# Edge transfers issued two iterations ahead, and the output tile's channels issued ahead of ScalarE's copy, in a graph layer's edge loop

**Profiler page.** How to read it: one execution, slowest core, us unless ns; L and a number is a source line. 1 busy time by engine, 2 the same in 40 slices (tenths; PEclk the granted TensorE clock), 3 DMA queues, 4 the chain that set the end, 5 groups by cost and what they waited for, 6 DMA issues and landing times.

```text
span 1058.1 us, 36828 instructions
## 1 busy us (share of the span) xinstructions
PE 913.0 (86%) x10544; PEld 606.7 (57%) x10544; DVE 774.4 (73%) x2320; ACT 418.0 (40%) x1195; POOL 784.3 (74%) x827
## 2 busy tenths in 40 slices
PE   8888989889888888888888889888888898889887
PEld 7555656555556555555565556555555565555555
DVE  6677777777777777777777777777777777777776
ACT  5334343434343434343434343434343434343433
POOL 5777777777777777777777777777777777777773
PEclk9899998999999999999999999999999989999999
DMA  8344443434343434344434343434443433443441
GB/s 247 105 102 110 103 111 101 110 102 110 102 110 102 110 102 110 102 110 102 110 102 110 102 110 102 110 102 110 103 109 103 109 103 109 103 110 103 110 103 40
DMA packets 127349, 114.23 MB, mean 108 GB/s; under 512 B 59714, under 2 KB 105996, under 8 KB 127340
## 3 DMA queue, kind: packets, MB, share of 16 engines
q0 software_dynamic: 38688, 66.08, 24.2%
q1 hardware_dynamic: 60204, 31.91, 11.4%
q10 hardware_dynamic: 28448, 16.13, 5.1%
HBM read 107.12 MB, written 6.92 MB: 108 GB/s over the span
## 4 chain that ended last, share of the span: by engine, by line
POOL 30%; issue 27%; DMA 17%; DVE 12%; PE 7%; DVEq 4%; POOLq 1%; SPq 0%; ACTq 0%; ACT 0%
POOL arena L483 30%; DMA arena<-h_table,index 14%; DVE arena L790 6%; DVE arena L781 3%; PE bank L1086 2%; DMA xa_t<-xa_dram 2%; PE bank L1122 2%; DVEq L329 1%; PE bank L1060 1%; DVEq L348 1%; DVE newton L874 1%; DVEq L776 1%; DVEq L906 1%; DVE rel L934 0%; PE bank L1034 0%
## 5 line engine op out<-in xcount | busy, mean ns | idle before, releaser
L483 POOL DMA_INDIRECT arena<-h_table,index x806 | 771.4, 957 | 256.7 <-issue 222.9
L1086 PE MATMUL bank<-arena,selector 128*32 128x192 f32 (+2 forms) x6448 | 360.9, 331 | 27.5 <-DVE arena L790 25.7
L790 DVE TENSOR_TENSOR arena<-bank,arena 128x288 f32<-128x288 f32 x806 | 332.3, 448 | 0.0
L781 DVE TENSOR_TENSOR arena<-bank,arena 128x256 f32<-128x256 f32 x461 | 179.9, 390 | 184.5 <-DMA arena<-h_table,index 170.3
L1086 PEld LDWEIGHTS bank<-arena,selector 128*32 128x32 f32 x6448 | 235.5, 110 | 88.7 <-DVE arena L790 56.8
L1060 PE MATMUL bank<-weights,hidden 64*128 64x224 f32 x1614 | 228.9, 397 | 0.2 <-DVE arena L790 0.2
L1060 PEld LDWEIGHTS bank<-weights,hidden 64*128 64x128 f32 x1614 | 143.9, 196 | 116.4 <-issue 111.0
L1047 PE MATMUL bank<-edges,weights 128*128 128x512 f32 x232 | 128.2, 637 | 69.9 <-DMA edges<-edges_dram 67.3
L818 DVE TENSOR_TENSOR selector<-arena,attr 128x512 f32<-128x512 f32 x174 | 135.4, 778 | 13.6 <-PE bank L1086 8.6
L538 ACT ACTIVATE hidden<-bank 128x512 f32<-128x512 f32 x116 | 63.1, 544 | 154.2 <-PE bank L1047 152.0
L569 ACT ACTIVATE acc_t<-acc_k 128x512 f32 x57 | 35.9, 630 | 167.0 <-DVE acc_c L839 163.9
(11 more groups left out here) (109 smaller groups left out, 532.6 us busy)
## 6 DMA issues: line engine op xcount, KB each, us to landing
edges<-edges_dram SPq DMA_DIRECT2D x58, 256.0 KB, 2.7
arena<-h_table,index POOLq DMA_INDIRECT x806
edges<-edges_dram SPq DMA_DIRECT2D x58, 192.0 KB
rows_in<-rows_dram ACTq DMA_DIRECT2D x57, 80.5 KB
out_dram<-normed ACTq DMA_DIRECT2D x57, 80.0 KB
xa_t<-xa_dram ACTq DMA_DIRECT2D x57, 64.0 KB
index<-src_dram SPq DMA_DIRECT2D x174, 2.0 KB
attr<-attr_dram SPq DMA_DIRECT2D x58, 28.0 KB
```

The costliest lines, as they stand in the source:

```text
L483: pool.indirect_dma_start(out=gathered[:, j, :], out_offset=None, in_=table, in_offset=bass.IndirectOffsetOnAxis(ap=index[g // 2][:, col:c ...
L781: nc.vector.tensor_tensor(products[:, g, 0:n, AT_ES:].rearrange("p t (a c) -> p t a c", a=2)[:, :, :, 0:S_CH], wv[:, :, 0:2 * S_CH].rearra ...
L790: last = nc.vector.tensor_tensor(bass.AP(arena, products_at + (2 * g + k) * PROD, [[ARENA, P], [KIND_STEP, 3], [V_CH, 3], [1, V_CH]]), kin ...
L1086: last = nc.tensor.matmul(sums_ps[ab][c * WINDOW:(c + 1) * WINDOW, to:to + count * length], selector[:, j * P + c * WINDOW:j * P + (c + 1) ...
```

**Old kernel.**

| what | value |
|---|---|
| time, median of 3 runs | 1062.59 us (1061.94 to 1064.09) |
| profiled execution, and its span | 1059.92 us, 1058.1 us |
| busy: TensorE, weight loads | 913.0 us (86%), 606.7 us (57%) |
| busy: VectorE, ScalarE, GpSimd | 774.4 us (73%), 418.0 us (40%), 784.3 us (74%) |
| granted TensorE clock, 500 to 535 us | 1.00 |
| chain that ended last | GpSimd 30%, issue 27%, DMA 17%, VectorE 12%, TensorE 7% |

**Computes.**

```python
hid = silu(edge_scalars @ fc_w1 * _inv(R))          # edges x 64
w = hid @ fc_w2 * _inv(FC_HID)                      # edges x 224
es, ev = h_s[edge_src], h_v[edge_src]               # gather of 160 numbers per edge
m = products of w, es, ev and edge_attr             # m_s1, m_s2, m_v1, m_v2, m_v3
agg = segment_sum(m, edge_dst) * inv_nn             # per node
pre = s_or_v @ sc_w + agg @ lin2_w                  # per node, then gates
x = layernorm(x + gated)
```

**Patch.** The sync engine loads the `edges` of the iteration after next: the second pair's are issued ahead of the loop, and inside it the two halves move from the head of the iteration to behind the second and the third index transfer, under waits for TensorE's reading of the next iteration's half. The loop's last iteration so issues one load that no work uses, and its landing is awaited behind the store of the previous tile. ScalarE's queue issues `xa_t` before `stage_sums`; `rows_in` stays behind it.

```diff
+                def edges_of_next(it, half, pair):
+                    sp.wait_ge(s_hid_mm, it * 2 + (half + 1))
+                    load_edges(half, pair)
+
+                sp.reg_mov(next_tile_reg, 0)
+                to_next_pass()
+                after = pair_of(sp, pair_reg)
+                for half in range(len(HALVES)):
+                    edges_of_next(1, half, after)
                 with sp.Fori(0, iterations(sp)):
                     it = sp.snap(reg, min_val=1, max_val=pairs * max_passes)
-                    v, j = pair_of(sp, pair_reg), pass_of(sp, pass_reg)
-                    tile_of(sp, tile_reg, first_tile_of(sp, v), j)
-                    advance(sp, pair_reg, pass_reg, step_reg, v, j)
-                    following = pair_of(sp, pair_reg)
-                    for half in range(len(HALVES)):
-                        sp.wait_ge(s_hid_mm, it * 2 + (half + 1))
-                        load_edges(half, following)
+                    sp.reg_mov(index_reg, pair_reg)
+                    following = pair_of(sp, index_reg)
+                    to_next_pass()
+                    after = pair_of(sp, pair_reg)
                     for q in range(len(INDEX_COLS)):
                         sp.wait_ge(s_prod, it * NG + 2 * (q + 1))
                         load_index(q, following)
...
+                        if q in (1, 2):
+                            edges_of_next(it + 1, q - 1, after)
                     sp.reg_add(reg, reg, 1)
...
+                for half in range(len(HALVES)):
+                    sp.wait_ge(s_edges[half], loaded)
...
-            def load_rows(it, tile):
+            def load_channels(it, tile):
 
                 act.wait_ge(s_fin, it + 1)
                 act.dma_start(xa_t[:, :], xa_d[:, bass.ds(tile * P, P)]).then_inc(s_xa_rows, 16)
+
+            def load_rows(it, tile):
+
                 act.wait_ge(s_yv, it + 1)
                 act.dma_start(rows_in[:, :], rows_d[bass.ds(tile * P, P), :]).then_inc(s_rows, 16)
...
+                    load_channels(it, tile)
                     stage_sums(it, tile)
                     load_rows(it, tile)
```

More of the change, by code:

```diff
@@ L407, in _ @@
                     sp.register("sync_pass") as pass_reg, sp.register("sync_step") as step_reg, \
-                    sp.register("sync_tile") as tile_reg, sp.register("stored") as stored_reg:
+                    sp.register("sync_tile") as tile_reg, sp.register("next_tile") as next_tile_reg, \
+                    sp.register("index_pair") as index_reg, sp.register("stored") as stored_reg, \
+                    sp.register("loaded") as loaded_reg:
                 sp.reg_mov(reg, 1)
@@ L412, in _, with to_next_pass @@
                 sp.reg_mov(pass_reg, 0)
+                def to_next_pass():
+                    v, j = pair_of(sp, pair_reg), pass_of(sp, pass_reg)
+                    sp.reg_mov(tile_reg, next_tile_reg)
+                    tile_of(sp, next_tile_reg, first_tile_of(sp, v), j)
+                    advance(sp, pair_reg, pass_reg, step_reg, v, j)
+                def edges_of_next(it, half, pair):
[6 more added lines that the diff above has]
+                    edges_of_next(1, half, after)
                 with sp.Fori(0, iterations(sp)):
                     it = sp.snap(reg, min_val=1, max_val=pairs * max_passes)
-                    v, j = pair_of(sp, pair_reg), pass_of(sp, pass_reg)
-                    tile_of(sp, tile_reg, first_tile_of(sp, v), j)
-                    advance(sp, pair_reg, pass_reg, step_reg, v, j)
-                    following = pair_of(sp, pair_reg)
-                    for half in range(len(HALVES)):
-                        sp.wait_ge(s_hid_mm, it * 2 + (half + 1))
-                        load_edges(half, following)
+                    sp.reg_mov(index_reg, pair_reg)
+                    following = pair_of(sp, index_reg)
+                    to_next_pass()
+                    after = pair_of(sp, pair_reg)
                     for q in range(len(INDEX_COLS)):
@@ L434, in _ @@
                 sp.reg_mul(stored_reg, reg, 16)
+                sp.reg_add(loaded_reg, stored_reg, 16)
                 stored = sp.snap(stored_reg, min_val=16, max_val=16 * (pairs * max_passes + 1))
+                loaded = sp.snap(loaded_reg, min_val=32, max_val=16 * (pairs * max_passes + 2))
                 previous = sp.snap(tile_reg, min_val=0, max_val=LIMIT - 1)
```

**Predicted.** The prediction took GpSimd's 806 gathers, one every 1.26 us, to bound the kernel. It counted nothing inside the loop and 0.8 us saved at the end: 1062.6 - 0.8 = 1061.8 us, within 1058.8 to 1064.2 us.

**After the run.** About level: a run takes 0.45% less time than it did.

On the chip of the times before, the changed kernel takes 1057.87 us (median of 6 runs, 1057.36 to 1059.02) against 1062.49 us (6 runs, 1061.94 to 1064.09). The ratio is 0.9955, 95% interval 0.9942 to 0.9968: 4.6 us faster. On a third chip the gain was 8.1 us, on a fourth nothing that can be measured (see the experiments).

What follows compares the result with a forecast made beforehand.

Steps and rivals of the forecast that it cites:

- GpSimd paces the loop: In the loop, GpSimd's 806 gathers, one every 1.26 us, were said to bound the kernel, with no gap over 0.30 us.
- 104.5 us of its waits: TensorE's waits in the loop, 67.3 us for edges and 37.2 us for channels; their removal was counted as nothing.
- About 12 us: Gathers' pitch over median plus gap, 0.015 us each, about 12 us in all; some might go when the transfers move.
- 0.8 us at the end: In the last iteration's chain, up to 1.1 us of the wait for channels could go; 0.8 us was taken.
- The other side: Edges landing beside gathers lengthen each iteration's by 0.05 us, 2.9 us over 57 iterations, about 1064.9 us; slower had chance 0.11.

**Why the prediction was wrong.**

**The main cause.** The changed kernel is faster because VectorE's third selector product of each iteration no longer runs at the start of a gather. GpSimd sets the pace with 806 gathers, one after the other, and a gather that starts while VectorE multiplies two SBUF operands into the selector takes longer: 90 gathers of the kernel before, 0.13 us after whose start such a product ran, took 1.048 us, the others 0.945 us. The third product ended a median 0.18 us after the tenth gather of the iteration had started, and 0.07 us before it in the changed kernel; that gather's losses fell from 3.9 us to nothing. The sixth gather, past whose start the second product runs, lost 2.0 us more (4.1 to 6.1 us). The gathers' busy time fell from 771.4 to 769.2 us, which is the difference of their stretch, 2.2 us. With the third product moved by itself on VectorE and no transfer touched, the kernel took 1054.21 instead of 1059.87 us, 5.7 us less; the tenth gather's losses fell to 0.04 us, and the stretch behind the last gather was 1.5 us shorter than in the kernel before. With the products cut into one piece per tile the moved transfers brought only 0.9 us (1059.58 against 1060.48 us), and the gathers of both kernels lost the same, 11.3 and 11.4 us over 0.945 us each; with the products whole the transfers brought 8.1 us on the same chip (1060.72 against 1068.79 us). By the Trainium skill, SBUF — State Buffer, section "Who interferes with whom", VectorE with two SBUF inputs and GpSimd reading SBUF exclude each other; the two means above agree with it for the start of a gather, and a product that begins later in a gather delays nothing (170 gathers, 0.945 us).

**How the transfers come into it.** The edges no longer fly beside the fifth and the sixth gather of an iteration: these land a median 2.54 and 2.64 us after their start, before 3.24 and 2.98 us. VectorE's third multiplication, which waited for them, starts 2.75 us after the sixth gather in one iteration of the trace instead of 3.19 us (509.97 - 507.22 and 511.84 - 508.65), and the third product behind it comes earlier by as much as was needed. The delay moved to the gathers that now share their flight with the edges: the twelfth lands after 3.40 us, before 2.75 us.

**GpSimd paces the loop, and never stands still for longer than the usual gap: right.** In both traces the gap before every gather but the first is 0.30 or 0.31 us.

**TensorE holds up no gather, so 104.5 us of its waits are worth nothing inside the loop: this step failed.** It put the gain inside the loop at nothing; in the traced pair it measures 2.2 us, nearly all of the 2.6 us by which the spans differ. The waits did go, and TensorE took them again as waits for VectorE's products (its matmuls that sum the products waited 25.7 us for VectorE before and 148.2 us after). No gather waited less, since none had waited. But a gather can be lengthened without waiting, and what TensorE and the transfers do sets where VectorE's products fall. With the channels issued earlier and nothing else, VectorE began its iteration 0.67 us earlier, its first two products fell on gather starts, and the kernel took 1079.5 instead of 1059.87 us. With the edges moved alone it took 1063.88 us. Both halves lose on a chip where the whole change was not run; on three other chips the whole gained 4.6 us, 8.1 us and nothing. So neither half's time tells the sum.

**About 12 us stand between the gathers' pitch and the shortest pitch: right, but not followed up.** The prediction named them as something that may go "when the transfers move". About 9.3 us of them belong to the selector products (90 gathers, 0.103 us each); most of the rest is the gap, 0.3045 us in the mean and not 0.30 us. The timeline of VectorE beside GpSimd would have told of the products before the change: gathers of 1.08 and 1.00 us, and 0.95 us where no product stood at the start.

**0.8 us at the end: not there.** From the last gather's start to the end it is 17.1 us in both kernels, to within 0.1 us. The wait for the channels went, and the chain runs through a gather that lands after 3.12 us instead, with the load of edges that no work uses issued at 1030.99 us beside it. That this load is what delayed it is argued from the times, not tried. With the channels issued earlier and nothing else the end was 16.4 us, 0.7 us shorter; with the edges moved alone it was 19.6 us. So the edges' part of the change seems to have taken back what the channels' part gave.

**The other side, transfers that lengthen each iteration's gathers: the wrong agent.** Lengthened gathers are the way in which such a change turns slower, but by a product's position and not by a transfer beside them. Its price was also added up wrongly: 1061.8 and 2.9 us make 1064.7 us, not 1064.9 us, and both lie above the forecast range's upper end of 1064.2 us.

**What stays open.** The size. In the traced pair the spans differ by 2.6 us and in the timed runs of that chip by 4.6 us. The traced execution of the kernel before took 1059.92 us, 2.6 us less than the median of its timed runs, and that of the changed kernel 0.5 us less; so 2 us of the gain are in no trace. On the chip with the 8.1 us the kernel before was not traced, and that they are in the gathers is argued from the cut products. On the chip without a gain the difference was 0.2 us of 1059 us, with 3.8 us less at the tenth gather and 3.6 us more at the third, fourth and sixth. What the third product does to the changed kernel when it is put later again, with no transfer moved, was not measured. Why the same kernels stand some tenths of a microsecond differently on different chips was not found. The forecast range, with 1058.8 us at its lower end, missed the 1057.87 us that were measured by 0.9 us.

**What to carry to other kernels.**

Where GpSimd's gathers set the pace, look at the durations one by one, by their place in the iteration, before calling the engine full: a few at 1.0 to 1.5 us among many at 0.945 us name the instruction that collides. Put VectorE's instructions with two SBUF operands where no gather starts, or between two starts; here the move of one line brought 5.7 us where the move of the transfers brought 0 to 8 us by chance of position. And when such a collision exists, a change to any other engine has to be judged by what it does to the positions: here each half alone cost time (4.0 and 19.6 us), while the whole, on other chips, gained 0 to 8 us.

**What the runs showed of the hardware.**

- A gather of these kernels is lengthened by a VectorE instruction with both operands in SBUF that already runs when it starts and still runs 0.13 us later. One that ended 0.26 us after the start cost 0.14 us (508.65 us in the kernel before), one that ended 0.54 us after it 0.41 us (462.75 us with the channels alone): the loss is the overlap less 0.126 us, to within 0.01 us, in all 80 gathers of the kernel before that started while a selector product ran and 0.13 us after whose start it still ran.
- What begins later in a gather costs it nothing: a product of 0.94 us that began 0.32 us after one gather's start and ended 0.01 us after the next one's left both at 0.95 us (507.26 us in the run with the earlier product).
- A product that began no more than 0.04 us ahead of a gather did not lengthen it either and lasted longer itself: in three of the traces seven such gathers took 0.944 to 0.949 us, and the products before them 0.73 to 0.76 us instead of 0.68 to 0.69 us.
- VectorE's multiplications with one operand in PSUM cost the gathers nothing: 229 gathers of the kernel before at 0.945 us.
- Cutting a product of 0.69 us into four of 0.28 us frees a gather after one piece as a rule, but not always: in one trace 76 of 88 gathers that lost time waited for one piece and 12 for more, one of them 0.33 us.
- 448 KB of edges in flight delay the landing of a gather of 80 KB by about 0.7 us (3.24 against 2.54 us), while its issue on GpSimd stays at 0.945 us.
